# Attention on TensorE: two value blocks between the low parts of an even and an odd pair of query steps

**Trace summary.** One profiled execution on the slowest core, in us unless ns is written; L12 is line 12 of the kernel. 1 busy time (PEld: TensorE's weight loads), 2 busy tenths in 40 slices (PEclk: granted clock), 3 DMA queues, 4 the chain that ended last, 5 costly groups with the idle time before them and its releaser, 6 DMA issues. The chain is left out here.

```text
span 2055.3 us, 79486 instructions
## 1 busy us (share of the span) xinstructions
PE 1966.7 (96%) x33472; PEld 967.3 (47%) x33472; DVE 1708.9 (83%) x2218; ACT 1191.0 (58%) x3119; POOL 1027.9 (50%) x1339
## 2 busy tenths in 40 slices
PE   6996999999999999999999999999993899999998
PEld 4563444444444444444444444444442576666775
DVE  5684899999999999999999999999993777777774
ACT  3564666666666666666666666666661444544444
POOL 2333677777777777777777777777760000000000
PEclk9998999999999999999999999999996899999999
DMA  5678231223212412133122321232004122333220
GB/s 161 215 245 215 36 58 23 50 45 49 50 24 50 65 29 50 23 61 59 23 50 40 54 50 23 50 58 36 4 13 138 51 80 81 92 92 83 74 83 24
DMA packets 307116, 139.30 MB, mean 68 GB/s; under 512 B 210160, under 2 KB 294768, under 8 KB 306704
## 3 DMA queue, kind: packets, MB, share of 16 engines
q1 hardware_dynamic: 289368, 117.19, 26.4%
q10 hardware_dynamic: 17464, 17.81, 2.7%
HBM read 90.88 MB, written 44.07 MB: 66 GB/s over the span
## 5 line engine op out<-in xcount | busy, mean ns | idle before, releaser
L782 PE MATMUL s_ps<-e_shift,stat_e 128*32 128x512 f16 x12288 | 847.9, 381 | 0.0
L745 DVE TENSOR_REDUCE neg_max<-s_ps 128x2 f32<-128x1024 f32 x512 | 626.0, 1223 | 122.1 <-PE s_ps L798 122.1
L710 ACT ACTIVATE probs<-s_ps,shift 128x512 f32<-128x512 f32 x1024 | 694.1, 682 | 48.8 <-ACT shift L706 1.9
L678 POOL TENSOR_TENSOR stat_k<-q_rep,mask_b 128x128 f16<-128x128 f16 x1024 | 478.6, 499 | 386.2 <-PE s_ps L798 385.0
L751 DVE STREAM_TRANSPOSE pt<-probs 128x1024 f32<-128x1024 f32 x513 | 633.1, 1234 | 0.7 <-ACT probs L710 0.7
L782 PEld LDWEIGHTS s_ps<-e_shift,stat_e 128*32 128x32 f16 x12288 | 280.3, 96 | 436.2 <-issue 209.2
L682 POOL TENSOR_TENSOR stat_e<-q_shift,mask_r 128x1024 f16<-128x1024 f16 x256 | 484.4, 1892 | 0.0
L782 PE MATMUL s_ps<-k_rep,stat_k 128*32 128x512 f16 x4096 | 397.6, 379 | 0.0
L706 ACT ACTIVATE shift<-neg_max 128x2 f32<-128x2 f32 x512 | 104.4, 204 | 430.0 <-DVE neg_max L745 429.7
L814 PE MATMUL o_ps<-pt,vq 64*32 64x256 f32 x8496 | 325.6, 378 | 22.9 <-DVE pt L740 19.7
L1049 POOL TENSOR_TENSOR rstd<-vare,half 128x4 f32<-128x4 f32 x16 | 16.1, 1006 | 431.3 <-DVE vare L1091 431.3
(11 more groups left out here) (155 smaller groups left out, 1940.9 us busy)
## 6 DMA issues: line engine op xcount, KB each, us to landing
k_rep<-qk_scratch SPq DMA_DIRECT2D x60, 256.0 KB, 5.1
qk_scratch<-qk SPq DMA_DIRECT2D x95, 128.0 KB
x_in<-in_x SPq DMA_DIRECT2D x19, 512.0 KB, 5.9
o_scratch<-o_acc SPq DMA_DIRECT2D x17, 512.0 KB, 3.2
vq<-v_scratch SPq DMA_DIRECT2D x64, 128.0 KB, 5.0
inv<-inv_scratch SPq DMA_DIRECT2D x32, 256.0 KB
pv<-o_scratch SPq DMA_DIRECT2D x32, 256.0 KB
out_x<-y SPq DMA_DIRECT2D x16, 512.0 KB, 3.1
```

The source lines that it names most:

```text
L678: last_ = nc.gpsimd.tensor_tensor(stat_k[:, slot, u], q, m, ALU.mult)
L710: nc.scalar.activation(probs[:, pp, u * T:(u + 1) * T], s_ps[:, pp, u], ACT.Exp, bias=shift[:, pp, u:u + 1], scale=SOFT, accum_out=sums[:, ...
L745: nc.vector.tensor_reduce(neg_max[:, pp], s_ps[:, pp], AX.X, ALU.max, negate=True)\
L782: last_ = nc.tensor.matmul(s_ps[32 * g:32 * g + 32, half, u], stat(g), moving(g), start=start, stop=stop, skip_group_check=True)
```

**Starting point.**

- median of 3 runs: 2060.79 us (2059.61 to 2061.2)
- the profiled execution: 2057.07 us, span 2055.3 us
- TensorE matmuls busy: 1966.7 us, 96% of the span
- TensorE weight loads busy: 967.3 us, 47%
- VectorE busy: 1708.9 us, 83%
- ScalarE busy: 1191.0 us, 58%
- GpSimd busy: 1027.9 us, 50%
- granted TensorE clock, mean: 0.982 of full speed

**Reference program.**

```python
# x (16, 512, 256), 16 heads of 16; E are the projected encodings of 1023 relative positions
Q, K, V = heads(h @ Wq + bq), heads(h @ Wk + bk), heads(h @ Wv + bv)
E = (rel_sinusoidal_enc(512, 256) @ Wpos + bpos).reshape(1023, 16, 16)
scores_K = einsum('bhqd,bhkd->bhqk', Q, K)
scores_E = rel_to_abs(einsum('bhqd,rhd->bhqr', Q, E))   # query q reads E at key - query
att = softmax((scores_K + scores_E) / 4, axis=-1)
O = einsum('bhqk,bhkd->bhqd', att, V)
...
```

**Patch.** The value blocks no longer come one ahead of each pair. Two of them stand in each odd pair, and that pair begins with its low parts and ends with its strips; even pairs keep their order (strips, then low parts). On TensorE the order becomes: strips of an even pair, its low parts, two value blocks (which the loop now issues ahead of the odd pair), low parts of the odd pair, its strips, strips of the next even pair. In an odd pair the low parts start the accumulation and the last strips end it. The score buffers go from two to three and the output buffers from two to one, with the waits counted anew, and LAG goes from 3 to 2.

```diff
-    LAG = 3
+    LAG = 2
+    SB = 3
...
-    s_ps = pb("s_ps", [P, 2, 2, T], f32)
-    o_ps = pb("o_ps", [P, NCH, G // 2, T], f32)
+    s_ps = pb("s_ps", [P, SB, 2, T], f32)
+    o_ps = pb("o_ps", [P, G // 2, T], f32)
...
-            act.sem_inc(exp_done, 4)
+            act.sem_inc(exp_done, 2 * SB)
...
-                    nc.scalar.activation(probs[:, pp, u * T:(u + 1) * T], s_ps[:, pp, u], ACT.Exp,
+                    nc.scalar.activation(probs[:, pp, u * T:(u + 1) * T], s_ps[:, k % SB, u], ACT.Exp,
...
-                               o_ps[:, cp, :, 0:CH * R].rearrange("p g (s r) -> p g r s", r=R)).then_inc(o_ready, 1)
+                               o_ps[:, :, 0:CH * R].rearrange("p g (s r) -> p g r s", r=R)).then_inc(o_ready, 1)
...
-                nc.vector.tensor_reduce(neg_max[:, pp], s_ps[:, pp], AX.X, ALU.max, negate=True)\
+                nc.vector.tensor_reduce(neg_max[:, pp], s_ps[:, k % SB], AX.X, ALU.max, negate=True)\
...
-                dve.wait_ge(exp_done, 2 * k + 6)
+                dve.wait_ge(exp_done, 2 * k + 2 * SB + 2)
...
-                        last_ = nc.tensor.matmul(s_ps[32 * g:32 * g + 32, half, u], stat(g), moving(g),
+                        last_ = nc.tensor.matmul(s_ps[32 * g:32 * g + 32, n // 2 % SB, u], stat(g), moving(g),
                                                  start=start, stop=stop, skip_group_check=True)
                     return last_
 
+                def low_round(start, stop):
+                    for g in range(G):
+                        for u in (0, 1):
+                            high = slice(u * BG * DH, (u + 1) * BG * DH)
+                            last_ = nc.tensor.matmul(s_ps[32 * g:32 * g + 32, n // 2 % SB, u],
+                                                     stat_k[high, slot, 2 * half + u, g], k_rep[hp][high, 1, g],
+                                                     start=start, stop=stop, skip_group_check=True)
+                    return last_
+
+                if half:
+                    pe.wait_ge(exp_done, n + 2)
+                    low_round(True, False)
                 for u in (0, 1):
-                    pe.wait_ge(exp_done, n + u + 1)
-                    if half == 0 and u == 0:
-                        pe.wait_ge(stat_ready, sets)
+                    if not half:
+                        pe.wait_ge(exp_done, n + u + 1)
+                        if u == 0:
+                            pe.wait_ge(stat_ready, sets)
                     at = S - 1 - step - u
                     for i, (ql, el) in enumerate(((u, 0), (1 - u, 0), (u, 1))):
                         strips(u, lambda g: stat_e[:, slot, 2 * half + u, ql, BG * g:BG * g + BG],
-                               lambda g: e_shift[hp][:, el, at:at + T], i == 0, False)
-                    strips(u, lambda g: stat_k[:, slot, 2 * half + u, g], lambda g: k_rep[hp][:, 0, g], False, False)
-                for g in range(G):
-                    for u in (0, 1):
-                        high = slice(u * BG * DH, (u + 1) * BG * DH)
-                        last_ = nc.tensor.matmul(s_ps[32 * g:32 * g + 32, half, u],
-                                                 stat_k[high, slot, 2 * half + u, g], k_rep[hp][high, 1, g],
-                                                 start=False, stop=True, skip_group_check=True)
+                               lambda g: e_shift[hp][:, el, at:at + T], not half and i == 0, False)
+                    last_ = strips(u, lambda g: stat_k[:, slot, 2 * half + u, g], lambda g: k_rep[hp][:, 0, g],
+                                   False, bool(half))
+                if not half:
+                    last_ = low_round(False, True)
                 last_.then_inc(s_ready, 1)
 
             def values_begin(n):
 
                 pe.wait_ge(t_done, n * PAIRS + 2)
-                pe.wait_ge(o_ready, n + 1)
+                pe.wait_ge(o_ready, n + 2)
...
-                        last_ = nc.tensor.matmul(o_ps[32 * bl:32 * bl + 32, buf, g, 0:CH * R], vq[vb][rows, bl, c],
+                        last_ = nc.tensor.matmul(o_ps[32 * bl:32 * bl + 32, g, 0:CH * R], vq[vb][rows, bl, c],
...
-                            if i < LAG:
-                                values(1 - hp, cp, NC - LAG + i)
-                            else:
-                                if i == LAG:
-                                    if cp:
-                                        pe.wait_ge(v_in[hp], 16 * G * (hh + 1))
-                                        alone(pe, passage_pe)
-                                    values_begin(hh * (2 * NCH) + (hp * NCH + cp))
-                                values(hp if cp else 1 - hp, 1 - cp, i - LAG)
+                            if i == LAG + 1:
+                                if cp:
+                                    pe.wait_ge(v_in[hp], 16 * G * (hh + 1))
+                                    alone(pe, passage_pe)
+                                values_begin(hh * (2 * NCH) + (hp * NCH + cp))
+                            if i % 2:
+                                for c in (i - LAG - 1, i - LAG):
+                                    if i < LAG:
+                                        values(1 - hp, cp, NC + c)
+                                    else:
+                                        values(hp if cp else 1 - hp, 1 - cp, c)
                             sets = hh * (4 * NCH * SETS) + (hp * NCH * SETS + cp * SETS + i // 2 + 1) * 2
                             scores(hp, cp * CH + 2 * i, hh * (2 * S) + (hp * S + cp * CH + 2 * i), i // 2 % 2, i % 2, sets)
```

More of the change, by code:

```diff
@@ L738, in _ @@
             nc.vector.memset(pt[0][:, :, (NC - LAG) * KB:], 1.0).then_inc(fill_ready, 1)
-            nc.vector.memset(o_ps[:, 0, :, 0:CH * R], 0.0).then_inc(fill_ready, 1)
+            nc.vector.memset(o_ps[:, :, 0:CH * R], 0.0).then_inc(fill_ready, 1)
             nc.vector.memset(pt[1][:, 0:FILL_A, :], 1.0).then_inc(fill_ready, 1)
```

**Estimate beforehand.** The prediction took TensorE to bound the attention; one passage fewer each way saves 0.20 to 0.22 us per two pairs, 256 times, 51 to 56 us in all, giving 2007 us, between 1998 and 2022.

**Effect.** New time over old: 0.9718, so faster.

The change makes the kernel faster: 2001.32 us, the median of 4 runs (1998.2 to 2008.61), against 2060.99 us for the kernel before in the same comparison (4 runs, 2059.61 to 2061.45). The ratio is 0.9718, with a 95% interval of 0.9699 to 0.9736. The difference is 59.7 us.

What follows compares the result with a forecast made beforehand.

Steps and rivals of the forecast that it cites:

- the 51 to 56 that had been worked out: Saving in the attention on TensorE's own path: 256 times 0.20 to 0.22 us per two pairs, 51 to 56 us.
- bound by TensorE alone: In the attention stage, matmuls follow one another on TensorE without a gap; one pair of query steps takes 2.61 us.
- half the passages between 128-row and 64-row matmuls: In the attention, two pairs hold one passage each way instead of two, saving 0.20 to 0.22 us per two pairs.
- The size of that term: Cost of passing between 128-row and 64-row matmuls on TensorE, put at about 0.10 us each way.
- The forecast's way to a slower time: Value blocks or low parts each drain separately, 0.11 us each: five passages for four, about 2089 us; chance of slower 0.05.
- The third buffer absorbs the uneven distances: Scores come ready about 3.0 and 2.1 us apart; the third score buffer lets VectorE absorb this.
- The forecast had VectorE keep up: VectorE, idle 0.24 us per pair, needs about 2.38 us of the new pair's 2.51.
- GpSimd was to lose 0.2 of its 1.5 us per two pairs: GpSimd idles 1.5 us per two pairs in the attention and loses 0.2 of it through the change.
- The single output buffer: It is copied out between two value blocks, with almost two pairs of time to do so.

**Why the prediction was right.**

It forecast 2007 us, and 1998 to 2022; 2001.3 us were measured. The mechanism held; the saving came out at 59.7 us, a little above the 51 to 56 that had been worked out.

- **What bounds the stage.** The forecast took the attention to be bound by TensorE alone, so that time taken out of its order comes off the end. It does: the strips span 58.1 us less, and the program takes 59.7 us less. TensorE's matmuls wait for nobody between 300 and 1400 us, before and after.
- **The main cause: half the passages between 128-row and 64-row matmuls.** Strips use all 128 rows of the array, low parts and values 64. At each change of the row count the next matmuls start about 0.11 us later than they do without one, and the weight loads of the new kind do not run ahead: they stand idle 0.42 us and start together with their first matmuls. The kernel before had four such changes in two pairs, the new order has two, and two pairs went from 5.23 to 5.00 us. Putting the low parts of the odd pairs back behind the strips, with three score buffers, one output buffer and neighbouring value blocks kept, gave 2059.84 us, the time of before (2061.54 us; ratio 0.9992, 0.997 to 1.0014). Low parts between the strips of the two steps, which makes six changes in two pairs, gave 2133.26 us. Two, four and six changes thus stand at 2001, 2060 and 2133 us with the same matmuls (0.05 us per two pairs of the last step, 13 us, fall on the value blocks, and their reason is open). With all strips rewritten on 64 rows, in a kernel that leaves out half of each of their products, low parts ahead of strips took 0.21 us instead of 0.33, and two pairs without a pause took 4.76 us, so it is the row count and not the kind of operand. That kernel as a whole took 2107.73 us, since TensorE often paused in it. The Trainium skill, "TensorEngine Tiling (Array Packing)", section "Key Properties", states that changing the tiling mode, and not just the tile, drains the TensorE. The trace agrees: a change between 128*32 and 64*32 costs 0.11 to 0.12 us here.
- **The size of that term was a little small.** It was read as 0.10 to 0.11 us a passage, from starts rounded to hundredths and 0.22 us for a round. Over several rounds a round takes 0.216 to 0.217 us (eight of them 1.73 us), low parts without a passage the same, and two value blocks 0.87. Two pairs then need 18 x 0.2165 + 0.87 = 4.77 us without any passage, which the 4.76 us just named confirm. Before, (5.23 - 4.77) / 4 = 0.115; after, (5.00 - 4.77) / 2 = 0.115. Two passages fewer, 256 times, are 59 us.
- **Value blocks and low parts follow one another freely.** The forecast's way to a slower time, 2089 us, was that each block of 64-row matmuls drains by itself. The two value blocks take 0.87 us together and the low parts behind them start at once; no such drain is seen.
- **The third buffer absorbs the uneven distances.** Scores come ready about 3 and 2 us apart in turn. The forecast had VectorE keep up, and it does: it still idles 0.36 us in two pairs. With two score buffers the kernel took 2095.18 us, 94 us more, since TensorE waited once in two pairs for the exponentials: the low parts of the odd pair started 1.21 us behind the values' start, not 0.87. So the order needs the buffer; without the order, the third buffer and the other changes together brought nothing (the 2059.84 us above).
- **The other engines.** GpSimd was to lose 0.2 of its 1.5 us per two pairs and has 1.26 left. The single output buffer caused no wait of TensorE between 300 and 1400 us.

**What to carry to other kernels.**

When TensorE is the bound, count the places where its matmuls change the number of rows of the array they use, and read their price from distances between starts. The signs here were a last round of 0.32 us where the others took 0.22, and weight loads idle for "issue" just there. Put matmuls of one row count together, even from two iterations that follow one another, by turning the order of accumulation in every second one; that changes no matmul. Grouping made the results come unevenly here, so the consumers needed a buffer more: without it a gain of 59.7 us turned into a loss against the kernel before (2095.18 us).

**What the runs showed of the hardware.**

- By its records, VectorE starts an instruction before the one ahead of it has ended, if it need not wait: in the kernel after, a row maximum at 797.82 us lasts 1.18 us and the transposition behind it starts at 798.93. With about 0.24 us idle in each pair, as in the kernel before, it needed (1100 - 96.6) / 421 = 2.38 us a pair; with one idle time of 0.36 us in two pairs, as after, (1100 - 74.5) / 441 = 2.33. So fewer and longer waits cost it less here than many short ones. The counts are the row maxima between 300 and 1400 us, the idle times those ahead of them. The group of the kernel before (busy us, mean ns, idle before):

```profile
L745 DVE TENSOR_REDUCE neg_max<-s_ps 128x2 f32<-128x1024 f32 x421 | 514.7, 1223 | 96.6 <-PE s_ps L798 96.6
```

The group of the kernel after:

```profile
L746 DVE TENSOR_REDUCE neg_max<-s_ps 128x2 f32<-128x1024 f32 x441 | 531.4, 1205 | 74.5 <-PE s_ps L783 74.5
```

The mean row maximum falls from 1223 to 1205 ns with the same work: behind a wait it takes 1.23 us, without one 1.18 to 1.19.

- TensorE kept about 0.2165 us a round with eight 64-row matmuls as with four of 128 rows, but with all strips in that form (and half of each of their products left out) it stood idle for "issue" 69.8 of 1100 us, in pauses of up to 2.4 us. This rewriting removes every passage but adds half as many matmuls again to the program, and at 2107.73 us it lost more than it gained; why TensorE paused was not isolated.
